# Sixteen matmuls of a constant ahead of the second turn and the first FFN product of quad 0, with new orders on the engines

## The diff under test

GpSimd fills a bf16 tile `busy` of 128x512 with ones once. TensorE gets a function `stay_warm(i)` of four matmuls of that tile with itself into PSUM bank O1, whose result nothing reads; it is called twice in front of `turn2(0)` and twice between `output_sums()` and `first_product(0, 0)`. The orders of the steps of all engines are laid anew; which blocks of `u_hi` ScalarE and which VectorE writes changes with them (25 and 7 as before). Of the orders the part from the second unit to the start of quad 0's FFN is shown, and the whole of TensorE's.

```diff
+        busy = sb("busy", [P, QW], BF16)
...
+            nc.gpsimd.memset(busy[:, :], 1.0).then_inc(pool_const, 1)
...
@@ ScalarE
-            decay_input(4); input_term(4); decay_input(5); softplus_part(2); input_term(5); decay(1); high_x(0)
-            square_decay(1); decay(2); square_decay(2); step_decay(2); gelu(0, 0); gelu(0, 1); high_hidden(0, 0)
+            decay_input(3); input_term(3); copy_xt(2); softplus_part(1); copy_xt(3); whole_w2(); decay_input(4)
+            step_decay(1); decay_input(5); softplus_part(2); input_term(4); decay(1); square_decay(1); high_x(0)
+            step_decay(2); decay(2); input_term(5); gelu(0, 0); square_decay(2); gelu(0, 1); gelu(0, 2); copy_sums()
...
@@ VectorE
-            residual(1); stats2(0); stats2(1); hidden_bias(); step_sizes(1); aggregate2(0); sum_steps(1); mask_w2()
-            carry_steps(1); normalise2(0); step_sizes(2); step_input(1); sum_steps(2); correct(1); carry_steps(2)
-            reciprocal(1); terms(1); low_x(0); sum_terms(1); correct(2); carry_terms(1); state_out(1); reciprocal(2)
+            inverse_deviation1(14, 2); normalise1(14, 2); normalise1(12, 2); residual(0); residual(1); stats2(0)
+            step_sizes(1); stats2(1); sum_steps(1); aggregate2(0); mask_w2(); carry_steps(1); normalise2(0)
+            step_sizes(2); hidden_bias(); sum_steps(2); step_input(1); correct(1); reciprocal(1); carry_steps(2)
+            terms(1); low_x(0); sum_terms(1); correct(2); carry_terms(1); state_out(1); reciprocal(2); step_input(2)
...
@@ TensorE
+            def stay_warm(i):
+
+                pe.wait_ge(pool_const, 5)
+                pe.wait_ge(winv_done, 2)
+                for _ in range(4):
+                    nc.tensor.matmul(O[1][:, :], busy[:, 0:P], busy[:, :], start=True, stop=True)
...
-            warm_up(); widen_bias(); turn1(0); weight_sums(0); project(0); project(1); weight_sums(1); turn1(1)
-            project(2); project(3); turn1(2); attention_out(0); attention_out(1); hidden_shift(); turn1(3); project(4)
-            project(5); turn2(0); output_sums(); first_product(0, 0); first_product(0, 1); attention_out(2)
-            first_product(0, 2); first_product(0, 3); attention_out(3); first_product(0, 4); first_product(0, 5)
-            attention_out(4); first_product(0, 6); first_product(0, 7); attention_out(5); turn2(1); attention_out(6)
-            output_rows(); first_product(1, 0); first_product(1, 1); attention_out(7); first_product(1, 2)
+            warm_up(); widen_bias(); turn1(0); weight_sums(0); project(0); project(1); weight_sums(1); hidden_shift()
+            turn1(1); project(2); project(3); turn1(2); attention_out(0); attention_out(1); turn1(3); project(4)
+            project(5); stay_warm(0); stay_warm(1); turn2(0); output_sums(); stay_warm(2); stay_warm(3); first_product(0, 0); first_product(0, 1); attention_out(2)
+            first_product(0, 2); attention_out(3); first_product(0, 3); first_product(0, 4); first_product(0, 5)
+            attention_out(4); first_product(0, 6); first_product(0, 7); attention_out(5); attention_out(6); turn2(1)
+            attention_out(7); output_rows(); first_product(1, 0); first_product(1, 1); first_product(1, 2)
...
```

More of the change, by code:

```diff
@@ L53 @@
 NCOLS = COLS["gb"].stop
-HI_ACT = ((0, 0), (0, 1), (0, 3), (0, 6), (0, 4), (0, 7), (1, 2), (1, 0), (1, 1), (1, 4), (1, 5), (1, 7), (2, 1),
-          (2, 2), (2, 5), (2, 4), (2, 6), (2, 7), (3, 0), (3, 1), (3, 2), (3, 3), (3, 5), (3, 6), (3, 7))
-HI_DVE = ((0, 2), (0, 5), (1, 3), (1, 6), (2, 3), (2, 0), (3, 4))
+HI_ACT = ((0, 3), (0, 0), (0, 6), (0, 4), (0, 5), (0, 7), (1, 2), (1, 1), (1, 0), (1, 4), (1, 3), (1, 5), (1, 7),
+          (2, 3), (2, 4), (2, 5), (2, 6), (2, 7), (3, 1), (3, 2), (3, 3), (3, 5), (3, 4), (3, 6), (3, 7))
+HI_DVE = ((0, 1), (0, 2), (1, 6), (2, 0), (2, 2), (2, 1), (3, 0))
 class Unit:
@@ L401, in hidden_scales @@
                                         ALU.mult).then_inc(alpha_done, 1)
[L403 to L408, removed]
+            gather(0); gather(2); gather(1); gather(3); gather(4); gather(6); gather(5); gather(7); gather(10)
+            gather(9); gather(11); gather(8); gather(12); gather(15); gather(13); gather(14); inverse_deviation2(0, 4)
+            inverse_deviation2(4, 4); add_squares(0, 0); add_squares(0, 1); add_end(0); inverse_deviation2(8, 4)
+            add_squares(1, 0); add_squares(1, 1); add_end(1); inverse_deviation2(12, 4); square_mean(0)
+            hidden_scales(0); add_squares(2, 0); add_squares(2, 1); add_end(2); square_mean(1); hidden_scales(1)
+            add_end(3); square_mean(2); hidden_scales(2); square_mean(3); hidden_scales(3)
         @block.scalar
@@ L569, in _ @@
             nc.scalar.preload_act_table_set("natural_log_exp_and_others")
[L571 to L574, removed]
@@ L575, in _ @@
-            normalise1(8, 4); decay_input(2); input_term(2); rough_deviation1(12, 2); rough_deviation1(14, 2)
-            input_term(3); decay_input(3); copy_xt(2); softplus_part(1); whole_w2(); copy_xt(3); step_decay(1)
-            decay_input(4); input_term(4); decay_input(5); softplus_part(2); input_term(5); decay(1); high_x(0)
-            square_decay(1); decay(2); square_decay(2); step_decay(2); gelu(0, 0); gelu(0, 1); high_hidden(0, 0)
-            gelu(0, 2); high_hidden(0, 1); gelu(0, 3); square(0, 0); square(0, 2); gelu(0, 4); gelu(0, 5)
@@ L580, in _ @@
[L580 to L589, removed]
+            lay_bias(1); softplus_of_a(); lay_bias(2); rough_deviation1(0, 2); rough_deviation1(2, 2); lay_bias(3)
@@ new lines, in _ @@
+            weight_sums(0); copy_xt(0); round_weights(0); decay_input(0); weight_sums(1); decay_input(1)
+            rough_deviation1(4, 2); softplus_part(0); rough_deviation1(6, 2); round_weights(1); step_decay(0)
+            rough_deviation1(8, 4); input_term(0); input_term(1); decay(0); square_decay(0); copy_xt(1)
+            normalise1(8, 4); decay_input(2); rough_deviation1(12, 2); input_term(2); rough_deviation1(14, 2)
+            decay_input(3); input_term(3); copy_xt(2); softplus_part(1); copy_xt(3); whole_w2(); decay_input(4)
@@ new lines, in _ @@
+            step_decay(1); decay_input(5); softplus_part(2); input_term(4); decay(1); square_decay(1); high_x(0)
+            step_decay(2); decay(2); input_term(5); gelu(0, 0); square_decay(2); gelu(0, 1); gelu(0, 2); copy_sums()
+            square(0, 0); gelu(0, 3); gelu(0, 4); high_hidden(0, 3); high_hidden(0, 0); gelu(0, 5); square(0, 2)
+            square(0, 4); gelu(0, 6); gelu(0, 7); high_hidden(0, 6); high_x(1); square(0, 6); high_hidden(0, 4)
+            gelu(1, 0); gelu(1, 1); high_hidden(0, 5); gelu(1, 2); high_hidden(0, 7); high_hidden(1, 2); gelu(1, 3)
@@ new lines, in _ @@
+            gelu(1, 4); high_hidden(1, 1); high_hidden(1, 0); high_hidden(1, 4); gelu(1, 5); high_hidden(1, 3)
+            square(1, 0); square(1, 2); high_x(2); gelu(1, 6); gelu(1, 7); square(1, 4); square(1, 6); gelu(2, 0)
+            high_hidden(1, 5); gelu(2, 1); gelu(2, 2); gelu(2, 3); high_hidden(1, 7); gelu(2, 4); high_hidden(2, 3)
+            gelu(2, 5); high_x(3); gelu(2, 6); square(2, 0); square(2, 2); gelu(2, 7); high_hidden(2, 4); square(2, 4)
+            gelu(3, 0); square(2, 6); high_hidden(2, 5); high_hidden(2, 6); gelu(3, 1); high_hidden(2, 7); gelu(3, 2)
@@ L590, in _ @@
+            high_hidden(3, 1); gelu(3, 3); high_hidden(3, 2); high_hidden(3, 3); gelu(3, 4); gelu(3, 5); square(3, 0)
+            square(3, 2); high_hidden(3, 5); square(3, 4); high_hidden(3, 4); gelu(3, 6); gelu(3, 7)
+            high_hidden(3, 6); high_hidden(3, 7); square(3, 6)
         @block.vector
@@ L970, in _ @@
-            carry_steps(1); normalise2(0); step_sizes(2); step_input(1); sum_steps(2); correct(1); carry_steps(2)
-            reciprocal(1); terms(1); low_x(0); sum_terms(1); correct(2); carry_terms(1); state_out(1); reciprocal(2)
-            step_input(2); terms(2); residual(2); sum_terms(2); stats2(2); carry_terms(2); residual(3); state_out(2)
-            stats2(3); aggregate2(1); residual(4); high_hidden(0, 2); stats2(4); normalise2(1); low_hidden(0, 0)
-            low_hidden(0, 1); low_x(1); low_hidden(0, 2); residual(5); end_bias(); stats2(5); low_hidden(0, 3)
@@ L975, in _ @@
[L975 to L984, removed]
@@ L985, in _ @@
-            variance(1); centre(1, 3); low_hidden(3, 2); low_hidden(3, 3); add_squares(2, 1); hidden_sum(2, 0)
-            fold_squares(2); high_hidden(3, 4); hidden_sum(2, 1); finish(1, 0); hidden_sum(2, 2); centre(2, 0)
-            finish(1, 1); low_hidden(3, 4); centre(2, 1); centre(2, 2); finish(1, 2); hidden_sum(2, 3); centre(2, 3)
-            variance(2); add_squares(3, 1); add_squares(3, 2); finish(1, 3); low_hidden(3, 5); add_squares(3, 3)
-            low_hidden(3, 6); low_hidden(3, 7); finish(2, 0); fold_squares(3); hidden_sum(3, 0); hidden_sum(3, 1)
@@ L990, in _ @@
```

(61 more changed lines are left out.)

## The computation

```python
h = table[tokens] + bias                                   # 2048 x 256 per core
# attention: layer norm, two projections, a decay scan over the sequence, output product
x = layernorm(h)
dA = exp(A * softplus(x @ Wd.T + bd)); conv = cumprod(dA); Ct = shift(conv)
z = (dA - 1) / (A + EPS) * (x @ WB.T + bB) / (Ct + EPS)
h = h + (Ct * Ct * cumsum(z)) @ Wo.T + bo
# FFN, 256 -> 1024 -> 256, weights rounded to three values
x = layernorm(h)
g = gelu(layer_norm(x, g1, b1n) @ ternary(w1).T + b1)
h = h + layer_norm(g, g2, b2n) @ ternary(w2).T + b2
```

## Where the time went without the edit

| | before |
|---|---|
| time, median of 3 runs | 141.58 us (141.49 to 144.15) |
| time of the profiled execution | 141.69 us |
| span of the slowest core in it (core 2) | 140.0 us, granted clock 0.904 |
| spans of the eight cores | 136.2 to 140.0 us |
| granted clock of the eight cores | 0.853 to 0.941 |
| busy on core 2: TensorE, VectorE, ScalarE, GpSimd | 105.3, 116.7, 102.8, 53.4 us |
| chain of waits: TensorE, ScalarE, issue, DMA, VectorE | 58%, 19%, 7%, 6%, 6% |

### Profiler output for the unedited kernel

The page is one execution under the profiler, slowest core; times in us unless marked ns, Lnnn a source line. Parts: engine busy times, 40 slices in busy tenths (PEclk is TensorE's granted clock), DMA queues, the critical chain, the costliest instruction groups (busy, mean ns, idle before and its releaser), DMA issues.

```text
span 140.0 us, 2047 instructions; the slowest of 8 cores (136.2 to 140.0 us)
## 1 busy us (share of the span) xinstructions
PE 105.3 (75%) x600; PEld 70.3 (50%) x600; DVE 116.7 (83%) x333; ACT 102.8 (73%) x159; POOL 53.4 (38%) x58
## 2 busy tenths in 40 slices
PE   5930049014989760799999999999999999999900
PEld 5800048014756140233446466756687767868900
DVE  5819677959989968947689994989999899999973
ACT  3080368999999999964987977799899896778000
POOL 5778888840000400000060606118372207549150
PEclk9999999955599985556999999999999999999995
DMA  1878999760000000000015690075209864279435
GB/s 9 115 184 216 270 207 172 108 78 2 0 0 5 2 0 0 0 0 0 0 37 112 129 161 14 0 150 108 52 2 169 169 117 150 44 106 147 157 114 186
DMA packets 9075, 12.22 MB, mean 87 GB/s; under 512 B 932, under 2 KB 7464, under 8 KB 9064
## 3 DMA queue, kind: packets, MB, share of 16 engines
q0 software_dynamic: 4704, 7.34, 31.3%
q1 hardware_dynamic: 4360, 4.75, 12.5%
HBM read 4.75 MB, written 2.10 MB: 49 GB/s over the span
## 4 chain that ended last, share of the span: by engine, by line
PE 58%; ACT 19%; issue 7%; DMA 6%; DVE 6%; POOL 1%; DVEq 1%; POOLq 0%; ACTq 0%
PE H L1083 22%; PE O L1115 10%; PE X L1068 5%; PE X L1115 5%; DMA E<-table,idx 5%; PE T L998 3%; ACT bt L448 3%; PE O L1129 3%; PE X L1129 3%; PE X L1052 2%; ACT xb L438 2%; ACT xnT L431 2%; PE X L1064 2%; ACT acc L566 1%; ACT u_lo L555 1%
## 5 line engine op out<-in xcount | busy, mean ns | idle before, releaser
L503 ACT ACTIVATE gf<-H,b_eff,gelu_scale 128x512 f32<-128x512 f32 x32 | 24.6, 776 | 9.3 <-PE H L1083 8.9
L1083 PE MATMUL H<-x_hi,t 128*128 128x512 f16 x64 | 26.0, 406 | 4.4 <-issue 4.4
L1083 PE MATMUL H<-x_lo,t 128*128 128x512 f16 x64 | 25.9, 405 | 0.0
L774 DVE SCALAR_TENSOR_TENSOR u_lo<-gf,g_s,u_hi 128x512 f16<-128x512 f32 x32 | 23.0, 746 | 0.0
L998 PE MATMUL T<-ident,xn 128*128 128x128 f32 x64 | 10.3, 314 | 16.3 <-DVE xn L655 14.2
L367 POOL TENSOR_SCALAR rs<-mv 128x4 f32<-128x4 f32 x4 | 2.1, 532 | 42.3 <-DVE mv L621 42.3
L998 PEld LDWEIGHTS T<-ident,xn 128*128 128x128 f32 x64 | 8.5, 162 | 18.7 <-DVE xn L655 15.0
L512 ACT ACTIVATE u_hi<-gf,g_s 128x512 f16<-128x512 f32 x25 | 17.1, 716 | 0.0
L360 POOL DMA_INDIRECT E<-table,idx x10 | 15.6, 1562 | 3.4 <-issue 3.4
L527 ACT ACTIVATE sq<-gf 128x1024 f32<-128x1024 f32 x16 | 16.4, 1051 | 0.2
L1115 PE MATMUL O<-t,u_lo 128*128 128x258 f16 x64 | 14.8, 272 | 0.0
(11 more groups left out here) (162 smaller groups left out, 253.5 us busy)
## 6 DMA issues: line engine op xcount, KB each, us to landing
sq<-sq POOLq DMA_DIRECT2D x6, 512.0 KB, 4.8
E<-end_bias_b POOLq DMA_DIRECT2D x4, 512.0 KB, 5.6
out<-E SPq DMA_DIRECT2D x3, 512.0 KB, 3.7
sq<-w_t SPq DMA_DIRECT2D x2, 512.0 KB
acc<-w_t SPq DMA_DIRECT2D x4, 256.0 KB
mat<-mats SPq DMA_DIRECT2D x1, 384.0 KB, 6.9
E<-table,idx POOLq DMA_INDIRECT x16, 6.0
out<-E SPq DMA_DIRECT2D x1, 256.0 KB, 2.2
```

What stands on the lines that cost most here:

```text
L503: nc.scalar.activation(gf[:, m, :], H[m % 2][:, :], ACT.Gelu, scale=gelu_scale[:, :], bias=b1_eff[:, m:m + 1]).then_inc(gelu_done, 1)
L774: nc.vector.scalar_tensor_tensor(u_lo[:, g % 2, m, :], gf[:, m, :], g2_s[:, m:m + 1], u_hi[:, g % 2, m, :], ALU.mult, ALU.subtract).then_i ...
L1083: last = nc.tensor.matmul(H[m % 2][:, :], t1[:, k, m * P:(m + 1) * P], x[:, g % 2, k, :], start=(k == 0 and x is x_hi), stop=(k == KD - 1 ...
```

## A guess before measuring

From 56.8 to 132.4 us the FFN was taken as bound by TensorE's matmuls, entered at the lower clock. 141.6 us, less 3.9 for the clock regained, plus 1.0 for the remaining hole, gave 138.7 us, range 136.0 to 141.9 us.

## On the chip

Slower: a run takes 3.1% more time than it did.

The changed kernel takes 145.64 us (median of 4 runs, 145.50 to 146.89), the kernel before, with a run beside it, 142.68 us. The ratio is 1.031, with a 95% interval of 1.016 to 1.046: the change made the kernel slower; whether by over 2% the interval leaves open. Medians here are over all runs and ratios over the runs that a comparison keeps, so that the two can differ by about one per cent.

A forecast was written before the change was run, and what follows sets the result against it.

The forecast's parts named there:

- The new matmuls cost what was forecast: Sixteen new matmuls ahead of the first product: 0.23 us each at full clock, 0.45 us at half; eight take 1.8 us.
- The hole that was to stay: Idle time of TensorE before the first product: of 4.18 us, about 2.4 us stay idle after eight new matmuls.
- The worth of a clock that stays up: First product and attention matmuls: 1.7 and 1.2 us on two groups of eight, about 1.0 us between, 3.9 us in all.
- The best core of before: Kernel before: its best core runs in 136.3 us against 140.0 us of the slowest, so the gain is within reach.
- the charge of 1.0 us for the hole that stays: Before the first product: 1.0 us added because the remaining hole may let one core's clock fall, new orders included.
- The feared way to slower: Before the second turn: clock already low, eight new matmuls take 3.6 us, push the turn 1.6 us; 143.2 us.

## Review

### Why the prediction was wrong

The prediction was 138.7 us, from 136.0 to 141.9, with 8% for slower by over 2%. The time is 145.64 us, 3.1% (1.6 to 4.6%) above the kernel before.

**The main cause.** On the slowest cores TensorE's clock is at the lower level for 10 to 14 us right behind the start of the first FFN product. The new orders make it so: TensorE still stands idle for 2.09 us ahead of the product, the clock falls up to 1.2 us behind its start, and with the attention matmuls of pair 3 brought forward by one place, between the third and the fourth block of the product, it stays low. Three experiments show it. With that one step put back the changed kernel takes 143.06 us, the same as the kernel before (ratio 1.001, 0.993 to 1.009), and in its profile no low time there is over 6.9 us. With eight more matmuls of the constant, which close the hole to 0.37 us, it takes 140.31 us and no core is low there. And without the sixteen matmuls, with the new orders alone, it takes 145.49 us (143.30 to 147.12), and the slowest core in the profile needs 85.6 us from the first product to the end, as in the changed kernel; with the sixteen matmuls added to the old orders it takes 141.59 us. So the matmuls of the constant are not the loss.

**What held.** The new matmuls cost what was forecast: 1.9 us for eight at the full clock, in idle time. The hole that was to stay, about 2.4 us, measured 2.09 us. The worth of a clock that stays up was right as well: from the start of the first product to the end a core takes 80 us with it, and the slowest core before took 83.2 us, so 3.2 us against the forecast 3.9. (The best core of before, which the forecast took as within reach at 136.3 us, was 136.2 us.)

**The step that failed** is the charge of 1.0 us for the hole that stays, "the hole that stays may still let one core fall for a while", with the new orders counted inside it and given no price of their own. Six of eight cores fell, and the slowest lost 5.6 us (85.7 us from the start of the product to the end, against 80.1 us with the hole closed). Before, the two longest falls began 5 us ahead of the product, and that part lay mostly in idle time; with the new orders, with the sixteen matmuls or without them, a fall came behind the start, so that all of it was paid in matmuls. The forecast did not ask what TensorE does while the clock is low, and that decided how long it stayed low: with a fall 0.5 us or more behind the start, 10.2 to 13.7 us on all twelve cores with the attention step brought forward, 6.8 to 6.9 us on all six with it put back.

**What the sum left out.** The new orders bring the sum over the second weights forward on ScalarE and its scale on VectorE, both of which work in order. Where the load came late, ScalarE waited 3.9 to 4.8 us, and the first product of three cores started near 59.4 us. In the profiled execution that start is 2.7 us later than on the slowest core before, of 5.2 us in all. It is not what the median hangs on: with these steps put back, and no wait for that load over 0.8 us, the kernel still took 146.11 us, and its slowest core, low for 13.6 us, took 85.6 us from the first product to the end.

**The feared way to slower**, that the clock has fallen before the new matmuls come and that they push the turn by 1.6 us, did not happen: they took 1.9 us for eight, and the turn behind them still waited 1.02 us for VectorE.

The Trainium skill, "TensorE: Matmul & The Clock Gate", section "What's actually happening", says that the chip sets this clock by how busy the engine has lately been. The runs agree for the hole: closed to 0.37 us, it leaves all eight cores at the higher level. They show besides that TensorE can be without a gap and still at the lower level: core 1 of the changed kernel was busy for 6.00 of 6.00 us and granted half. Its windows (length, then busy time of TensorE, weight load, VectorE, ScalarE, GpSimd; then the granted clock, DMA share and GB/s):

```profile
60.00:66.00 6.00, 6.00 (x15) 2.33 (x14) 4.25 (x10) 4.22 (x6) 0.00 (x0) 0.51 0.00 0
66.00:72.00 6.00, 6.00 (x15) 2.24 (x14) 4.31 (x14) 2.64 (x4) 0.00 (x0) 0.50 0.00 0
```

**Left open.** Why the new front (the steps ahead of the first product, in their new order) puts the fall behind the start of the product and the old one ahead of it was not isolated; nor was what in the attention matmuls, their 64 rows, their type or the three-row matmul beside them, goes with the longer low time. With two attention steps put behind the fourth block the kernel took 148.29 us, but that edit also made TensorE wait up to 1.7 us for ScalarE, so it does not settle this. Granted clocks over time were read from one execution of each kernel.

### What to carry to other kernels

Filler matmuls ahead of a stretch bound by TensorE should close the hole: under the new orders the clock fell on six of eight cores with 2.09 us left, and on none with 0.37 us, and a fall behind the start of the stretch is paid for in full. Where a fall can't be ruled out, ask which matmuls run while the clock is low, and measure it: one attention step put behind four more products took the loss away (143.06 us), two of them moved together made the kernel slower still (148.29 us). Look at the granted clock of every core, since the slowest sets the time. A step brought forward on an engine that works in order takes its load's arrival with it: compare it with the landing on all cores, not on the fastest.

### What the runs showed of the hardware

- Two cores whose clock fell at the same point, 0.5 us behind the start of the product, had it back after 6.8 and 13.7 us; the first went on with products, the second came to the attention matmuls of a pair after four. The two were alike up to the fifth product, which starts 0.2 us ahead of the rise.
- In the three kernels with the new orders, the attention matmuls of pair 3 brought forward and a hole of 2 us or more, twenty of 24 cores fell near the start of the product. The length went with when: 3.4 us on the eight cores where the fall came up to 0.4 us behind the start or ahead of it, 13.6 to 13.7 us on the five with 0.5 to 0.9 us, 10.2 to 10.3 us on the seven with 1.1 to 1.4 us. A fall 0.4 us behind the start and one 0.5 us behind it lay up to 10 us of low clock apart. With the attention step put back, falls 0.6 to 1.2 us behind lasted 6.8 to 6.9 us.
- With two attention steps put behind the fourth block, TensorE of the slowest core stayed at half clock for 17 us (69.2 to 86.2 us) with hardly an idle moment; most of its work there was f32 matmuls, those of the attention, transposes and `output_rows`.
- Matmuls of a constant, all ones in bf16, whose result nothing reads, can hold the clock: 28 of them around the second turn, ahead of the product, left all eight cores at the higher level from its start until the last 2 to 6 us, and the kernel before became 1.4% faster with them alone (139.96 us, ratio 0.986, 0.976 to 0.995).
